# Expert rows written to one array per choice instead of added to two arrays, and another order of the steps on four engines

**Profiler page.** How to read it: one execution, slowest core, us unless ns; L and a number is a source line. 1 busy time by engine, 2 the same in 40 slices (tenths; PEclk the granted TensorE clock), 3 DMA queues, 4 the chain that set the end, 5 groups by cost and what they waited for, 6 DMA issues and landing times.

```text
span 284.8 us, 8096 instructions; the slowest of 8 cores (276.0 to 284.8 us)
## 1 busy us (share of the span) xinstructions
PE 223.6 (79%) x3207; PEld 179.8 (63%) x3207; DVE 202.6 (71%) x513; ACT 136.3 (48%) x270; POOL 101.8 (36%) x140
## 2 busy tenths in 40 slices
PE   0058649998998979959897897867879794997994
PEld 0034426775686666647666776636779693996983
DVE  1286996727948934797998988787999576385644
ACT  2004235647044072544577777433747573475740
POOL 6795251337000025010201120103547788378410
PEclk9999977999999997997999999787999999699999
DMA  6769907084010200155245535421123532345452
GB/s 149 221 152 232 237 15 198 5 205 160 2 58 2 87 2 0 46 160 171 78 118 177 152 85 153 123 85 37 40 39 50 75 50 31 54 40 61 51 156 70
DMA packets 19117, 27.27 MB, mean 96 GB/s; under 512 B 2274, under 2 KB 13802, under 8 KB 19080
## 3 DMA queue, kind: packets, MB, share of 16 engines
q1 hardware_dynamic: 15684, 22.58, 29.1%
q0 software_dynamic: 2976, 3.70, 9.6%
q10 hardware_dynamic: 420, 0.47, 0.7%
HBM read 23.00 MB, written 3.75 MB: 94 GB/s over the span
## 4 chain that ended last, share of the span: by engine, by line
PE 45%; DVE 28%; DMA 13%; ACT 5%; issue 4%; POOL 3%; SPq 1%; DVEq 0%; POOLq 0%; ACTq 0%
DMA xg<-z_rows,row_in 7%; PE banks L1261 6%; PE banks L1286 6%; DMA xin<-in_x_dram 5%; PE banks L1103 4%; DVE wexps L1663 4%; DVE pooled L1579 3%; PE banks L1071 3%; PE banks L1114 2%; PE banks L911 2%; PE banks L869 2%; PE banks L1123 2%; ACT prob L1415 2%; PE banks L1094 2%; DVE select L1714 2%
## 5 line engine op out<-in xcount | busy, mean ns | idle before, releaser
L762 POOL TENSOR_TENSOR rstd<-spread,mhalf 108x3 f32<-108x3 f32 x8 | 8.4, 1045 | 62.9 <-DVE spread L1530 58.7
L1807 DVE TENSOR_TENSOR he<-he,he 128x384 f16<-128x384 f32 x36 | 19.2, 553 | 16.2 <-ACT he L1466 16.1
L1286 PE MATMUL banks<-wexps,he 128*128 (+1 forms) x324 | 30.6, 249 | 0.0
L832 POOL DMA_INDIRECT xg<-z_rows,row_in x17 | 22.8, 1343 | 21.5 <-DVE row_in L1741 9.2
L1349 ACT ACTIVATE wexps<-stage 128x768 f16<-128x768 f32 (+1 forms) x32 | 23.4, 759 | 10.0 <-DMA stage<-in_L_ffn_W_dram 7.2
L1286 PEld LDWEIGHTS banks<-wexps,he 128*128 128x128 f16 x324 | 27.3, 99 | 0.7
L1663 DVE TENSOR_TENSOR wexps<-stage,wexps 128x576 f16<-128x576 f32 (+2 forms) x32 | 26.7, 850 | 0.4 <-ACT wexps L1349 0.2
L937 PE MATMUL banks<-cwrep,prob 112*108 112x192 f32 (+1 forms) x24 | 8.2, 485 | 23.0 <-DMA cwrep<-tok_channel_weights_dram 15.3
L1579 DVE TENSOR_REDUCE pooled<-xin 112x14 f32<-112x896 f32 x12 | 13.0, 1084 | 12.4 <-DMA xin<-in_x_dram 12.2
L1465 ACT ACTIVATE he<-banks 128x384 f32<-128x384 f32 x36 | 17.7, 491 | 7.1 <-PE banks L1261 6.3
L937 PEld LDWEIGHTS banks<-cwrep,prob 112*108 112x108 f32 (+1 forms) x24 | 5.1, 237 | 25.1 <-DMA cwrep<-tok_channel_weights_dram 15.3
(11 more groups left out here) (269 smaller groups left out, 563.3 us busy)
## 6 DMA issues: line engine op xcount, KB each, us to landing
xin<-in_x_dram SPq DMA_DIRECT2D x12, 392.0 KB, 11.9
stage<-in_L_ffn_W_dram SPq DMA_DIRECT2D x16, 288.0 KB, 3.0
stage<-in_L_ffn_W_dram SPq DMA_DIRECT2D x8, 384.0 KB, 3.3
stage<-in_L_ffn_W_dram SPq DMA_DIRECT2D x16, 192.0 KB, 3.5
z_rows<-z SPq DMA_DIRECT2D x2, 324.0 KB
wm_in<-in_L_attn_mlp_w_dram SPq DMA_DIRECT2D x1, 576.0 KB, 6.6
other_out<-no_rows SPq DMA_DIRECT2D x1, 576.0 KB, 6.4
out_dram<-hx SPq DMA_DIRECT2D x2, 243.0 KB
```

The costliest lines, as they stand in the source:

```text
L832: pool.indirect_dma_start(out=xg[i % NXG][:, :], out_offset=None, in_=z_rows, in_offset=rows_of(row_in, i))\
L1286: ins = mm(o, he16[i % NHB][:, a, j // 3, j % 3, :], w[:, b, j * D:(j + 1) * D], start=False, stop=(j == NJ - 1 and m == 2))
L1807: V.tensor_tensor(he16[i % NHB][:, 1, half], he[i % NHB][:, half], he16[i % NHB][:, 0, half], ALU.subtract)\
```

**Starting point.**

| what | us |
|---|---|
| median of 3 runs | 284.29 (283.43 to 285.73) |
| the profiled execution | 286.51 |
| its span, slowest core (6) | 284.8 |
| spans of cores 0 to 7 | 276.0, 282.2, 279.2, 280.0, 283.0, 279.5, 284.8, 278.9 |
| TensorE (PE) busy, core 6 | 223.6 (79%) |
| VectorE (DVE) busy | 202.6 (71%) |
| ScalarE (ACT) busy | 136.3 (48%) |
| GpSimd (POOL) busy | 101.8 (36%) |

**Computes.**

```python
h = concatenate([tok(x, channel_weights), txt], axis=1)      # (16, 324, 192)
h = h + attn_block(layernorm(h), ...)
# attn_block: windowed attention and causal linear attention on the same normed rows,
# projections, layer norm, and a 4x MLP with gelu, two residuals
h = h + ffn(layernorm(h), ...)

def ffn(x):                                                  # per token t
    gate = xt @ Wg + bg
    scores, idx = top_k(gate, 2)
    h = gelu(einsum('td,edh->eth', xt, W1) + b1[:, None, :])
    y = einsum('eth,ehd->etd', h, W2) + b2[:, None, :]
    comb = sum(one_hot(idx, 8) * scores[..., None], axis=1)
    return einsum('te,etd->td', comb, y)
```

**Change tried.** First, the results. A slot's row number now says which choice of its token it is (token, or 648 + token for the second). POOL writes the rows of 15 tiles plainly into an array `parts` with a half for each choice, so no write waits for an earlier one, except through the three buffers `yg`. Empty slots get a number beyond the bound and are skipped, in the writes and in the gathers of tiles 5 on. For that the normed rows are stored twice, `parts` is cleared whole (two stores of 576 KB for one), the residual goes through an array of its own, three more VectorE additions join it at the end, and `further_tiles` carries the row number as a third part. Second, the lists `ORDERS` of all four engines are replaced; among other things PE's `1.tok` steps (patch sums of sample 1 times the channel weights) now stand behind the first q, k, v and score steps of sample 0. The first lines of each list:

```diff
         ORDERS = dict(
             pe=(
-                "0.tok.0 0.tok.1 0.tok.2 0.T.0 0.qk.4 0.qk.5 0.qk.0 0.qk.1 1.tok.0 1.tok.1 1.tok.2 0.qk.6 0.qk.7 0.v.0 0.v.1 0.v.2 0.skt.0 "
-                "1.T.0 0.sc.0 1.qk.4 1.qk.5 1.qk.0 0.pa.0 0.pb.0 1.qk.1 1.qk.6 0.at.0 0.ste.0 0.qk.2 0.qk.3 1.qk.7 1.v.0 0.ssm.0 1.v.1 1.v.2 "
...
+                "0.tok.0 0.tok.1 0.tok.2 0.T.0 0.qk.4 0.qk.5 0.qk.0 0.qk.1 0.qk.6 0.qk.7 0.v.0 0.v.1 0.v.2 0.skt.0 0.sc.0 1.tok.0 1.tok.1 "
+                "1.tok.2 0.pa.0 0.pb.0 1.T.0 0.at.0 0.ste.0 0.qk.2 0.qk.3 1.qk.4 1.qk.5 1.qk.0 1.qk.1 1.qk.6 0.ssm.0 1.qk.7 1.v.0 0.sum.0 "
...
             act=(
-                "0.tk.0 0.wh.0 0.wh.1 0.eA.0 0.ex.0 0.ex.1 0.wh.2 0.sh.0 0.hi.0 0.sh.1 0.hi.1 1.tk.0 0.ex.2 0.ex.3 0.sh.2 0.va.0 0.va.1 "
...
+                "0.tk.0 0.wh.0 0.eA.0 0.ex.0 0.wh.1 0.ex.1 0.sh.0 0.hi.0 0.sh.1 0.hi.1 0.ex.2 0.ex.3 0.sh.2 0.va.0 0.va.1 0.sh.3 0.va.2 "
...
             dve=(
-                "0.red.0 0.red.3 0.pat.0 0.red.1 0.red.4 0.pat.1 0.red.2 0.red.5 0.pat.2 0.ln.0 0.cen.0 0.dia.0 0.wl.0 1.red.0 0.eB.0 1.red.3 "
-                "1.pat.0 1.red.1 1.red.4 0.el.0 1.pat.1 1.red.2 1.red.5 1.pat.2 0.el.1 0.lo.0 0.lo.1 1.ln.0 0.el.2 0.el.3 1.cen.0 1.dia.0 "
...
+                "0.red.0 0.red.3 0.pat.0 0.red.1 0.red.4 0.pat.1 0.red.2 0.red.5 0.pat.2 0.ln.0 0.wl.0 0.cen.0 0.dia.0 1.red.0 0.eB.0 1.red.3 "
+                "1.pat.0 1.red.1 1.red.4 0.el.0 0.el.1 0.lo.0 0.lo.1 0.el.2 0.el.3 1.pat.1 1.red.2 1.red.5 1.pat.2 0.nm.0 0.nc.0 1.ln.0 "
...
             pool=(
-                "0.bs.0 0.rs.0 0.rm.0 0.wl.1 0.wl.2 0.bs.1 1.rs.0 0.wl.3 1.rm.0 0.sl.0 0.sl.1 0.sl.2 1.sl.0 1.sl.1 0.sl.3 1.sl.2 1.sl.3 "
+                "0.bs.0 0.rs.0 0.wl.1 0.bs.1 1.rs.0 0.wl.2 0.rm.0 0.sl.0 0.sl.1 1.rm.0 0.sl.2 1.sl.0 1.sl.1 0.sl.3 1.sl.2 1.sl.3 0.wl.3 "
```

The core of the rest:

```diff
-        z_rows = nc.dram_tensor("z_rows", [S * L, 4 * DA], fp16, kind="Internal").ap()
-        other_out = nc.dram_tensor("other_out", [S * L + PAD_ROWS, D], fp32, kind="Internal").ap()
+        z_rows = nc.dram_tensor("z_rows", [TOP * S * L, 4 * DA], fp16, kind="Internal").ap()
+        parts = nc.dram_tensor("parts", [2 * 6 * 128, D], fp32, kind="Internal").ap()
...
             def store_rows(s):
 
-                rows = lambda b: b[s.n * L:(s.n + 1) * L, :].rearrange("(t p) d -> p t d", t=T)
+                rows = lambda b, at: b[at:at + L, :].rearrange("(t p) d -> p t d", t=T)
+                sp.wait_ge(s.z16_ready, 1)
+                for c in range(TOP):
+                    sp.dma_start(rows(z_rows, (c * S + s.n) * L), s.z16[:, :, :]).then_inc(s.rows_stored, 16)
                 sp.wait_ge(s.hx_saved, 4)
-                sp.dma_start(rows(out), s.hx[:, :, :]).then_inc(s.rows_stored, 16)
-                sp.wait_ge(s.z16_ready, 1)
-                sp.dma_start(rows(z_rows), s.z16[:, :, :]).then_inc(s.rows_stored, 16)
+                sp.dma_start(rows(residual_rows, s.n * L), s.hx[:, :, :]).then_inc(residual_stored, 16)
...
             def gather(i):
-                pool.wait_ge(row_in_ready, i)
+                if i <= NXG:
+                    pool.wait_ge(row_in_ready, i)
+                else:
+                    pool.wait_ge(rows_ready, i + 1)
                 if i > NXG:
                     pool.wait_ge(gT_full, i - NXG + 1)
...
-            def add(i):
+                if i <= NXG:
+                    pool.indirect_dma_start(out=xg[i % NXG][:, :], out_offset=None, in_=z_rows, in_offset=rows_of(row_in, i))\
+                        .then_inc(gathered[i % NXG], 16)
+                else:
+                    pool.indirect_dma_start(out=xg[i % NXG][:, :], out_offset=None, in_=z_rows, in_offset=rows_of(row_out, i),
+                                            bounds_check=TOP * S * L - 1, oob_is_err=False).then_inc(gathered[i % NXG], 16)
+
+            def write(i):
                 pool.wait_ge(rows_ready, i + 1)
                 pool.wait_ge(y_read, i + 1)
-
-                if i >= 2:
-                    pool.wait_ge(added[i % 2], 16 * (i // 2))
-                pool.indirect_dma_start(out=(out, other_out)[i % 2], out_offset=rows_of(row_out, i), in_=yg[i % NYG][:, :], in_offset=None,
-                                        compute_op=ALU.add).then_inc(added[i % 2], 16)
+                pool.indirect_dma_start(out=parts, out_offset=rows_of(row_out, i), in_=yg[i % NYG][:, :], in_offset=None,
+                                        bounds_check=TOP * S * L - 1, oob_is_err=False).then_inc(written[i % NYG], 16)
...
-                for part in (2, 3):
+                for part in (2, 3, 0):
...
+            dve.wait_ge(residual_loaded, 16)
             for k in range(3):
                 r = slice(2 * k, 2 * k + 2)
                 dve.wait_ge(result_steps, k + 1)
+                V.tensor_tensor(result[:, r, :], result[:, r, :], residual[:, r, :], ALU.add).then_inc(result_steps, 1)
```

More of the change, by code:

```diff
@@ L351, in early_fusion_moe_kernel @@
         token_of = later_1.take("token_of", [128, NT])
+        second_choice = later_1.take("second_choice", [128, NT])
         to_token = [later_1.take(f"to_token{i}", [128, ROWS, P], fp16) for i in range(KEPT)]
@@ L356, in early_fusion_moe_kernel @@
         bias_rows = nc.dram_tensor("bias_rows", [2, NE, HID + D], fp16, kind="Internal").ap()
-        z_rows = nc.dram_tensor("z_rows", [S * L, 4 * DA], fp16, kind="Internal").ap()
-        other_out = nc.dram_tensor("other_out", [S * L + PAD_ROWS, D], fp32, kind="Internal").ap()
+        z_rows = nc.dram_tensor("z_rows", [TOP * S * L, 4 * DA], fp16, kind="Internal").ap()
+        parts = nc.dram_tensor("parts", [2 * 6 * 128, D], fp32, kind="Internal").ap()
+        assert 2 * 6 * 128 >= TOP * S * L + PAD_ROWS
+        of_choice = parts[0:TOP * S * L, :].rearrange("(c p r) d -> c p r d", p=P, c=TOP)
+        by_token = out[0:S * L, :].rearrange("(p r) d -> p r d", p=P)
+        residual_rows = nc.dram_tensor("residual_rows", [S * L, D], fp32, kind="Internal").ap()
+        residual = no_rows[0:P, :].rearrange("p (r d) -> p r d", d=D)
         def wait_full(eng, s, name):
@@ L528, in early_fusion_moe_kernel @@
         cleared = sem("cleared")
-        added = [sem(f"added{i}_") for i in range(2)]
+        written = [sem(f"written{i}_") for i in range(NYG)]
         ramp_ready = sem("ramp_ready")
@@ L534, in early_fusion_moe_kernel @@
         at_tokens = sem("at_tokens")
+        residual_stored, residual_loaded = sem("residual_stored"), sem("residual_loaded")
         result_steps, result_ready = sem("result_steps"), sem("result_ready")
@@ L563, in early_fusion_moe_kernel @@
         LATE_SELECTION = {1: EARLY + 1, 0: EARLY + 2, 2: EARLY + 3}
-        NSETUP_PATCH, NSETUP = 1 + 2 * GC, 68
+        NSETUP_PATCH, NSETUP = 1 + 2 * GC, 67
         def slot_xT(k):
@@ L657, in _ @@
             load_biases(sp, 0)
-            sp.dma_start(other_out[0:6 * 128, :].rearrange("(p r) d -> p (r d)", p=128), no_rows[:, :])\
-                .then_inc(cleared, 16)
+            for half in range(2):
+                sp.dma_start(parts[6 * 128 * half:6 * 128 * (half + 1), :].rearrange("(p r) d -> p (r d)", p=128), no_rows[:, :])\
+                    .then_inc(cleared, 16)
             for m in range(NSLOT, len(all_pieces)):
@@ L663, in _ @@
                 store_rows(s)
[L664 to L667, removed]
+            sp.wait_ge(residual_stored, 16 * S)
+            sp.wait_ge(cleared, 32)
+            sp.dma_start(residual, residual_rows.rearrange("(p r) d -> p r d", p=P)).then_inc(residual_loaded, 16)
+            for a in range(NYG):
+                sp.wait_ge(written[a], 16 * ((ADDED + NYG - 1 - a) // NYG))
+            for c in range(TOP):
+                sp.dma_start((result, other_part)[c][:, :, :], of_choice[c]).then_inc(result_loaded[c], 16)
             for k in (0, 2):
@@ L670, in _ @@
                 r = slice(2 * k, 2 * k + 2)
-                sp.dma_start(by_partition(out)[:, r, :], result[:, r, :]).then_inc(stored[k], 16)
+                sp.dma_start(by_token[:, r, :], result[:, r, :]).then_inc(stored[k], 16)
             for k in range(3):
@@ L749, in _ @@
             note(iota(further_ramp[:, :], [[1, ND]], 0, 0))
-            note(iota(pad_row[:, :], [[1, 1]], S * L, 1))
-            step(iota(token_id[:, :], [[P, ST]], 0, 1))
+            note(iota(pad_row[:, :], [[1, 1]], TOP * S * L, 1))
+            note(iota(token_id[:, :], [[P, ST]], 0, 1))
             step(pool.memset(upto[:, :, :], 1.0))
@@ L755, in _ @@
             note(pool.memset(tokc[:, :, 1, :], 1.0))
-            step(pool.tensor_copy(tokc[:, :, 0, :], token_id[:, :, None].to_broadcast((P, ST, NT))))
             assert steps[0] == NSETUP, steps[0]
@@ L828, in gather @@
             def gather(i):
-                pool.wait_ge(row_in_ready, i)
+                if i <= NXG:
+                    pool.wait_ge(row_in_ready, i)
+                else:
+                    pool.wait_ge(rows_ready, i + 1)
                 if i > NXG:
```

(41 more changed lines are left out.)

**Estimate beforehand.** From about 198 us on it took PE as the bound wherever gathered rows are in time, which they often aren't. 284.3 - 5 (gathers) - 2.5 (samples' stage) + 0.3 gave about 277 us, 8 times in 10 between 270 and 284.

**After the run.** New time over old: 1.0239, so slower.

| | before | after |
|---|---|---|
| median, us | 284.58 | 291.24 |
| lowest to highest of 6 runs | 283.22 to 286.10 | 288.62 to 295.04 |
| ratio, 95% interval | | 1.0239 (1.0195 to 1.0283) |
| spans of cores 0 to 3 | 276.0, 282.2, 279.2, 280.0 | 283.0, 280.8, 283.3, 286.1 |
| spans of cores 4 to 7 | 283.0, 279.5, 284.8, 278.9 | 286.9, 283.5, 285.1, 293.3 |

The kernel became 2.4% slower; 277 us had been forecast.

A forecast was written before the change was run, and what follows sets the result against it.

The forecast's parts named there:

- the late gathers: Expert tiles: gathers queue on POOL behind chained adds; without them 7.5 us less on one core, 5 us in the maximum.
- 1.5 for the clock: Thirty matmuls after PE's wait of 4.26 us: 3.41 us for 1.86; the fallen clock cost at least 1.5 us.
- the second copy of the rows and the second clearing: Second store of the normed rows and second clearing: in no wait that shows, 0 to 0.5 us.
- The additions at the end: Kernel's end: three more additions, about 1.5 us, mostly hidden before PE's last matmuls are through if loads are early; 0.2 us.
- The samples' stage: PE's 7.7 us wait for sample 1's patch sums: new order does sample 0's steps first; 2.5 us gained, little certainty.
- The way to a slower kernel that the prediction named: Last norm and routing 5 us later, skipping DMAs cost POOL like adds: 287 us; slower by over 1% had 0.10.

The follow-up runs named there:

- new sums alone: The kernel after with the four lists of the kernel before: plain writes to one array per choice, rows stored twice, separate residual; 288.87 us, ratio 1.015.

**Why the prediction was wrong.**

The forecast was 277 us and the kernel took 291.24. The main cause of the slowdown is that the normed rows of the samples now reach memory late, just where the expert tiles start: of the 5.0 us by which the mean span of the cores rose, 2.7 came back when their stores were moved forward. The next is one more pass of additions at the very end, with 1.5 us. And on cores 4 to 7, which set the time, the gain that the plain writes were to bring did not come, since one gather each was held up for 5.3 to 6.2 us beside a busy VectorE. Against before, the mean span of cores 0 to 3 rose by 2.0 us and that of cores 4 to 7 by 8.1.

**The gain was put on the wrong cause; this was the step that failed by most.** The prediction put the late gathers on POOL's adds, which wait for one another, and took 5 us off the time for their going (6 us of waits on the core it looked at, and 1.5 for the clock). PE's waits for gathered rows were 9.9 us on the slowest core before and 12.1 on the slowest after. With the new sums alone the time was 288.87 us and these waits fell from 8.9 to 6.5 us in the mean, so 2.4 us; the way from the last normed rows to PE's last matmuls became 2.4 us shorter on cores 0 to 3 and 2.2 us longer on cores 4 to 7. A gather that took 5.01 us to issue had been read as POOL's queue. It ended 0.9 us after a chain of VectorE's work, as the long ones after do: core 7's took 5.33 us, issued at 242.59 in a stretch in which VectorE worked from 241.44 to 247.01 without a gap. With most of VectorE's weight copies cut to two columns (which makes its results differ) no gather took over 2.1 us, the time fell from 292.85 to 288.87 us, and on cores 4 to 7 the way from the last normed rows to PE's last matmuls fell by 3.8 us, on cores 0 to 3 by 1.1. The Trainium skill has this on the page "SBUF — State Buffer", section "SBUF: two separate sides": GpSimd and VectorE share a port pair that is held exclusively, and GpSimd can't write the descriptors of its DMAs while VectorE holds it. The traces agree in that the long gathers end 0.9 us after VectorE's chain. The page names VectorE's two-port modes, as of copies, for this; here a write of 4.15 us ran beside operations of two operands alone, so more than copies holds POOL up.

**The stores of the rows were counted as free; this step failed too.** The prediction gave the second copy of the rows and the second clearing "0 to 0.5 us" because they stood in no wait that the profile before showed. But before the change the first sample's rows left 7 us ahead of the second's, and the first gather waited for the row numbers. The new lists move VectorE's work on a late piece of the expert weights from ahead of the second sample's last norm (177.38 us on core 3) to just ahead of its normed rows (184.58); SyncE's in-order queue waits for it before it loads the last weight piece, and every store stands behind that load. So all stores leave in one burst, and it is 1.78 MB (four times 324 KB and twice 243) where it was 1.13. The first gather came 9.6 us behind the last normed rows instead of 5.4 in the mean of the cores, PE waited 3.4 to 4.9 us for it on most cores, and the matmuls behind the wait ran at about half speed (3.40 us for 1.86). Each half alone does less: with the new lists alone the gather came at 7.7 us and the time was the same as before (ratio 0.9994); with the new sums alone it came at 5.9 us. The mean span of the cores rose by 1.7 and 1.5 us alone. Together it rose by 5.0 us in the first runs and by 3.5 in the two runs that count of a repeat, so whether the two cost more than their sum is likely and not settled. With the row stores put ahead of the last weight load and of the residual's stores, all else as after, the time was 288.88 us, the gather came at 6.8 us and the mean span was 2.7 us shorter; of the 1.9 us that it still had over before, 1.2 are the end.

**The additions at the end were counted as hidden, and are not.** The prediction had 1.5 us of additions done before PE's last matmuls are through, and kept 0.2. They can't be: VectorE does them behind the low half of the last tile, about 1 us after those matmuls start, and then three passes of 1.4 us follow each other instead of two. From the start of the last matmuls to the end it was 7.3 us before and 8.9 after, in the mean. The extra pass itself moves the last one from 2.6 us behind the start of those matmuls to 3.75; the rest is later loads, on core 3 1.92 us of wait for the second array. To add the residual before the second array instead of after it changed nothing (8.8), since on six of the eight cores the order on VectorE holds all three passes and not a load.

**The slowest core decides, and the gain fell on the others.** Plain writes did free cores 0 to 3, which have no long gather any more; in the kernel after cores 4 to 7 kept one of 5.3 to 6.2 us. With the new sums alone cores 0 to 3 were 1.2 us faster than before and cores 4 to 7 4.2 us slower, in their mean spans, and the time follows the latter. It is not that VectorE is fuller on these four: core 3 has the same stretch of it without a gap, from 238.73 to 244.35 us, and its gather there took 1.25 us. The rows differ in one thing: on cores 0 to 3 the two parts of the VectorE step in which the gather is issued take 1.06 to 1.10 us together, with a pause of 0.05 to 0.08 us between them, and on cores 4 to 7 1.00 to 1.01. That this pause lets the gather through fits all eight cores of both traces of the kernel, but no run tested it, and why it falls so is open.

**The samples' stage gave under 1 us of the 2.5 forecast.** PE's wait for the patch sums did fall from 7.7 to 1.8 us on the slowest cores, as foreseen. The last normed rows came 0.9 us earlier with the new lists alone and 0.3 us with the whole change, in the mean of the profiled executions, and 0.9 us earlier in the mean of all six traces with the new lists against the two with the old. Where the rest of the saved wait went is not shown. The way to a slower kernel that the prediction named (a later last norm, and bounded transfers as dear as adds) isn't what happened: the norm was not later, and a write took 1.02 us on most occasions where an add took 1.59.

**What to carry to other kernels.**

Before more bytes or a new order of work are called free, ask what stands ahead of each transfer in its in-order queue: a load that waits for a buffer holds back every store behind it, and two harmless changes can meet there. For a pass at the end, look at what its own engine must do first, not only at when its data land. A software DMA that now and then takes five times its usual time should be laid beside VectorE's timeline before it is put down to its own queue: look whether it ends a fixed time after one of VectorE's operations.

**What the runs showed that was not expected.**

- GpSimd's indirect transfers slow down beside VectorE's work: 1.02 us on most occasions, up to 2.1 us on many, and 4.15 to 6.17 us for one or two on most cores, which end 0.9 us after a chain of VectorE's without a gap. Such a chain doesn't always hold them: 1.25 and 1.33 us were also seen in one, the first where two of VectorE's parts stood 0.05 us further apart. The long ones recur with the same durations: a write of 4.15 or 4.16 us, early in the tiles, stands on 36 of the 40 cores of the five traces with both new sums and new lists.
- A wait of PE costs more than itself: after a wait of 3.80 us the next 30 matmuls took 3.40 us, 1.5 more than at full clock, at a granted clock of 0.52.
- With bounded transfers POOL's queue moved 1536 packets on the slowest core for 2976 before, yet the kernel was slower: the number of rows moved was not what bound it.
